# Peer layer of a decoder block: experts numbered by two halves of six bits, gates spread in four square tiles of the array, output in two row tiles

## The diff under test

An expert's number is split into two halves of six bits instead of seven and five. One compare (`hot`, 1024 elements) makes both one-hots. The tokens of a group are told apart by parity: even tokens take the lower 64 partitions of hidden values and gates, odd tokens the upper 64. The product of the one-hots uses four 64x64 tiles of the array, two row tiles (token tile) by two column tiles (parity), into two banks, 16 tokens of each tile at a time, 8 double steps a group. The hidden layer has matmuls of 128 columns instead of 256, twice as many. The output contracts over 64 partitions in two row tiles, one for each parity, into two banks, with the up table in SBUF twice. The transposes of x move to a bank of the scores; residuals are loaded into the output's own buffer.

```diff
             HK = NH * K
             GROUPS = TILES // 2
+            H2 = P // 2
             NQ = 16
             TQ = P // NQ
-            CL = 32
-            RING = 4
-            SPARE = 2
-            dnT = se("dnT", [P, CC, CL, P])
-            up = se("up", [P, CL, C])
-            gelh = se("gelh", [P, 2, CL, 2, P])
-            hot_hi = se("hot_hi", [P, RING + SPARE, TQ, P])
-            hot_lo = se("hot_lo", [P, RING + SPARE, TQ, 2 * CL])
-            offs = se("offs", [P, 2 * CL])
-            x2_res = se("x2_res", [P, 2, 2, C])
+            NA = NQ // 2
+            LQ = NK // NQ
+            SLOTS = 4
+            dnT = se("dnT", [P, CC, NK // 2, P])
+            up = se("up", [P, NK, C])
+            gelh = se("gelh", [P, 2, NK, P])
+            hot = se("hot", [P, SLOTS, 2, TQ, NK])
...
-            pick = se("pick", [P, 2, HK, K])
-            half_key = se("half_key", [P, 2, HK])
-            upper = se("upper", [P, HK])
+            pick1 = se("pick1", [P, HK, K])
+            pick = pair[:, :, :, :].rearrange("p h a b -> p (h a) b"), pick1[:, :, :]
...
-            ps_xT = bank[2][:, :].rearrange("p (k a t) -> p k a t", k=CC, a=2)
+            ps_xT = bank[0][:, :].rearrange("p (k n) -> p k n", k=CC)
             ps_vals = bank[2][:, 0:3 * P].rearrange("p (v t) -> p v t", v=3)
-            ps_h = [bank[3 + i][:, :].rearrange("p (c n) -> p c n", c=2) for i in range(2)]
+            ps_h = [bank[3 + i][:, :].rearrange("p (l m) -> p l m", l=LQ) for i in range(2)]
             ps_a = [bank[5 + i] for i in range(2)]
-            ps_out = bank[7][:, :].rearrange("p (a c) -> p a c", a=2)
+            ps_out = bank[7][:, 0:C], bank[2][:, 0:C]
...
+            resg = x2_d.rearrange("(g m e) c -> g m e c", e=2, m=P)
+            outg = out_d.rearrange("(g m e) c -> g m e c", e=2, m=P)
+            rows_d = table_d[0:NK * NK].rearrange("(h l) w -> h l w", l=NK)
+            by_parity = table_d[0:NK * NK].rearrange("(h j b) w -> b h j w", b=2, j=NK // 2)
...
+                def load_res(g):
+                    if later(g, 1):
+                        sp.wait_ge(y_out, 16 * g)
+                    sp.dma_start(yo[:, :, :], one(resg, g)).then_inc(res_in, 16)
...
                 for i in range(4):
                     some = slice(8 * i, 8 * (i + 1))
-                    sp.dma_start(dn[:, some, :], rows_d[:, some, 0:C]).then_inc(dn_in[i], 16)
-                sp.dma_start(up[:, :, :], rows_d[:, :, C:2 * C]).then_inc(up_in, 16)
-                load_res(0, 0)
+                    for b in range(2):
+                        sp.dma_start(dn[half(b), some, :], by_parity[b][:, some, 0:C]).then_inc(dn_in[i], 16)
+                for c in range(2):
+                    sp.dma_start(up[half(c), :, :], rows_d[:, :, C:2 * C]).then_inc(up_in, 16)
...
-                    pool.tensor_tensor(hot_lo[:, slot(q)], hot_lo[:, slot(q)],
-                                       valsT[:, par, 2, TQ * q:TQ * (q + 1), None].to_broadcast([P, TQ, 2 * CL]),
+                    lo = hot[:, q % SLOTS, 1]
+                    pool.tensor_tensor(lo, lo, valsT[:, par, 2, TQ * q:TQ * (q + 1), None].to_broadcast([P, TQ, NK]),
                                        ALU.mult).then_inc(gated_ready, 1)
...
+                        pe.wait_ge(scores_read, 2 * g)
                         pe.wait_ge(x2T_ready, g)
                         pe.wait_ge(xn_ready, g)
                     for k in range(CC):
                         for a in range(2):
-                            mm = pe.transpose(ps_xT[:, k, a, :], x2_tile[:, par, a, k * P:(k + 1) * P], ident[:, :])
+                            mm = pe.transpose(ps_xT[:, k, a * P:(a + 1) * P], x2_tile[:, par, a, k * P:(k + 1) * P],
+                                              ident[:, :])
                     mm.then_inc(xT_mm, 1)
 
                 def score(g, a):
                     pe.wait_ge(xn_ready, g + 1)
+                    pe.wait_ge(x2T_ready, g + 1)
...
-                    for c in range(2):
+                    for i in range(LQ):
+                        lo = LQ * q + i
                         for k in range(CC):
-                            for half in range(2):
-                                rows = slice(half * P // 2, (half + 1) * P // 2)
-                                mm = pe.matmul(ps_h[q % 2][rows, c, :], dnT[:, k, 2 * q + c, rows],
-                                               x2T[:, k, :, :].rearrange("p a t -> p (a t)"),
+                            for c in range(2):
+                                mm = pe.matmul(ps_h[q % 2][half(c), i, :], dnT[:, k, lo // 2, half(lo % 2)], x2T[:, k, c, :],
                                                start=(k == 0), stop=(k == CC - 1))
                     mm.then_inc(h_mm, 1)
 
-                def coefs(g, q):
-
-                    pe.wait_ge(gated_ready, g * NQ + (q + 1))
-                    if later(g, 1) or q >= 2:
-                        pe.wait_ge(coef_ready, g * NQ + (q - 1))
-                    for t in range(TQ):
-                        for half in range(2):
-                            rows = slice(half * P // 2, (half + 1) * P // 2)
-                            mm = pe.matmul(ps_a[q % 2][rows, t * 2 * CL:(t + 1) * 2 * CL], hot_hi[:, slot(q), t, rows],
-                                           hot_lo[:, slot(q), t, :], start=True, stop=True)
+                def coefs(g, n):
+
+                    pe.wait_ge(gated_ready, g * NQ + 2 * (n + 1))
+                    if later(g, 1) or n:
+                        pe.wait_ge(coef_ready, g * NA + n)
+                    rest(pe, pe_rests)
+                    for t in range(2 * TQ // 2):
+                        for a in range(2):
+                            for c in range(2):
+                                at = 2 * t + c
+                                q = 2 * n + at // TQ
+                                mm = pe.matmul(ps_a[a][half(c), t * NK:(t + 1) * NK],
+                                               hot[half(a), q % SLOTS, 0, at % TQ, :], hot[half(a), q % SLOTS, 1, at % TQ, :],
+                                               start=True, stop=True)
                     mm.then_inc(a_mm, 1)
 
-                def output(g, par, a, some):
+                def output(g, par, some):
                     if some[0] == 0:
-                        pe.wait_ge(coef_ready, NQ * (g + 1))
-                        if a == 0 and later(g, 1):
+                        pe.wait_ge(coef_ready, NA * (g + 1))
+                        if within(g, 1):
+                            pe.wait_ge(valsT_ready, g + 2)
+                        if later(g, 1):
                             pe.wait_ge(sum3_done, g)
-                    for c in some:
-                        mm = pe.matmul(ps_out[:, a, :], gelh[:, par, c, a, :], up[:, c, :],
-                                       start=(c == 0), stop=(c == CL - 1))
-                    if some[-1] == CL - 1:
+                    for lo in some:
+                        for c in range(2):
+                            mm = pe.matmul(ps_out[c], gelh[half(c), par, lo, :], up[half(c), lo, :],
+                                           start=(lo == 0), stop=(lo == NK - 1))
+                    if some[-1] == NK - 1:
                         mm.then_inc(out_mm, 1)
...
                 def step(g, par):
-                    for q in range(NQ):
-                        coefs(g, q)
-                        if q == 10 and within(g, 1):
+                    for n in range(NA):
+                        coefs(g, n)
+                        if n == 5 and within(g, 1):
                             turn_vals(g + 1)
-                        if q == NQ - 1 and within(g, 2):
+                        if n == NA - 1 and within(g, 2):
                             turn(g + 2, par)
                         if within(g, 1):
-                            hidden(g + 1, q)
+                            hidden(g + 1, 2 * n)
+                            hidden(g + 1, 2 * n + 1)
+                    output(g, par, range(0, 8))
                     if within(g, 2):
                         score(g + 2, 0)
-                    output(g, par, 0, range(0, CL // 2))
+                    output(g, par, range(8, 24))
                     if within(g, 2):
                         score(g + 2, 1)
-                    output(g, par, 0, range(CL // 2, CL))
-                    output(g, par, 1, range(0, CL))
+                    output(g, par, range(24, NK))
...
-                    act.activation(x2T[:, :, :, :], ps_xT[:, :, :, :], ACT.Copy).then_inc(x2T_ready, 1)
+                    act.activation(x2T[:, :, :, :].rearrange("p k c m -> p k m c"),
+                                   ps_xT.rearrange("p k (m c) -> p k m c", c=2), ACT.Copy).then_inc(x2T_ready, 1)
...
-                    for p in range(2):
-                        dve.tensor_reduce(half_key[:, p, :], pick[:, p], AX.X, ALU.add)
-                    dve.drain()
```

(176 more changed lines are left out.)

15 lines of the change are left out of this document (6 added, 9 removed).

## The program it belongs to

```python
# b, s = 32, 256 (8192 tokens); C = 256; NH = 8 heads; K = 8; NK = 64 keys in each half
xn = batch_norm(x)                                          # over all tokens
q = (xn @ w_q.T).reshape(b, s, 2, NH, KD).transpose(2, 0, 1, 3, 4)
sim = einsum('pbnhd,hkpd->pbnhk', q, keys_p)
scores, idx = top_k(sim, K)
all_scores = (scores[0][..., :, None] + scores[1][..., None, :]).reshape(b, s, NH, K * K)
all_idx = (idx[0][..., :, None] * NK + idx[1][..., None, :]).reshape(b, s, NH, K * K)
sc, pk = top_k(all_scores, K)
indices = take_along_axis(all_idx, pk, axis=-1)             # 64 experts of 4096 for each token
hmid = einsum('bnd,bnhkd->bnhk', x, down[indices])
hmid = sigmoid(sc) * gelu(hmid)
x = layernorm(x + einsum('bnhk,bnhkd->bnd', hmid, up[indices]))
```

## The kernel as it stood

| | |
|---|---|
| time, median of 3 runs | 3133.74 us (3131.16 to 3136.03) |
| profiled execution | 3132.27 us, span 3130.5 us, mean granted TensorE clock 0.95 |
| PE (TensorE matmul) busy | 2819.5 us (90%), 30820 records |
| PEld (TensorE weight load) busy | 2202.5 us (70%) |
| DVE (VectorE) busy | 2729.4 us (87%), 8214 instructions |
| ACT (ScalarE) busy | 734.9 us (23%) |
| POOL (GpSimd) busy | 601.6 us (19%) |
| DMA | 93.85 MB, 30 GB/s |

### Profiler output for the unedited kernel

The page is one execution under the profiler, slowest core; times in us unless marked ns, Lnnn a source line. Parts: engine busy times, 40 slices in busy tenths (PEclk is TensorE's granted clock), DMA queues, the critical chain, the costliest instruction groups (busy, mean ns, idle before and its releaser), DMA issues. The chain is left out here.

```text
span 3130.5 us, 81576 instructions
## 1 busy us (share of the span) xinstructions
PE 2819.5 (90%) x30820; PEld 2202.5 (70%) x30820; DVE 2729.4 (87%) x8214; ACT 734.9 (23%) x1302; POOL 601.6 (19%) x604
## 2 busy tenths in 40 slices
PE   7960057699999999999999999999999999999997
PEld 5850045477777777777777777777777777777776
DVE  5667866799999999999999999999999999999975
ACT  4730035212222222222222222222222222222210
POOL 1320000122222222222222222222222222222221
PEclk9975579799999999999999999999999999999998
DMA  5550036100000000000000000000000000000000
GB/s 173 174 152 0 0 96 205 35 2 12 12 12 12 12 12 12 12 12 12 12 12 12 12 12 12 12 12 12 12 12 12 12 12 12 12 12 12 8 9 8
DMA packets 88572, 93.85 MB, mean 30 GB/s; under 512 B 6109, under 2 KB 86910, under 8 KB 88062
## 3 DMA queue, kind: packets, MB, share of 16 engines
q1 hardware_dynamic: 88206, 88.74, 9.2%
HBM read 60.94 MB, written 27.79 MB: 28 GB/s over the span
## 5 line engine op out<-in xcount | busy, mean ns | idle before, releaser
L970 POOL TENSOR_TENSOR hot_lo<-hot_lo,valsT 128x512 f32<-128x512 f32 x512 | 537.8, 1050 | 2350.4 <-DVE hot_lo L1227 2350.4
L1020 PE MATMUL bank<-x2T,dnT 128*64 128x256 f32 x8192 | 974.2, 381 | 0.4 <-ACT gelh L1122 0.4
L1043 PE MATMUL bank<-up,gelh 128*128 128x256 f32 x4096 | 894.4, 379 | 2.8 <-DVE gelh L1238 2.8
L1043 PEld LDWEIGHTS bank<-up,gelh 128*128 128x128 f32 x4096 | 779.4, 190 | 133.4 <-issue 28.7
L1225 DVE TENSOR_TENSOR hot_hi<-iota,valsT 128x1024 f32<-128x1024 f32 x512 | 830.4, 1622 | 15.7 <-ACT valsT L1117 15.7
L1020 PEld LDWEIGHTS bank<-x2T,dnT 128*64 128x64 f32 x8192 | 550.7, 138 | 232.6 <-issue 12.6
L1033 PEld LDWEIGHTS bank<-hot_lo,hot_hi 128*64 128x64 f32 x16384 | 569.3, 140 | 106.7 <-issue 40.0
L1033 PE MATMUL bank<-hot_lo,hot_hi 128*64 128x64 f32 x16384 | 574.5, 224 | 26.7 <-DVE gelh L1238 26.7
L1122 ACT ACTIVATE gelh<-bank 128x512 f32<-128x512 f32 x512 | 305.6, 597 | 812.8 <-PE bank L1020 812.1
L1238 DVE TENSOR_TENSOR gelh<-bank,gelh 128x512 f32<-128x512 f32 x512 | 347.8, 680 | 33.7 <-issue 24.3
L1227 DVE TENSOR_TENSOR hot_lo<-offs,valsT 128x512 f32<-128x512 f32 x512 | 352.1, 688 | 0.0
(11 more groups left out here) (146 smaller groups left out, 1941.3 us busy)
## 6 DMA issues: line engine op xcount, KB each, us to landing
x_scratch<-x_sb SPq DMA_DIRECT2D x64, 256.0 KB, 2.2
xT_sb<-in_xT SPq DMA_DIRECT2D x32, 256.0 KB, 2.8
x_sb<-in_x SPq DMA_DIRECT2D x32, 256.0 KB, 2.9
x_again<-x_scratch SPq DMA_DIRECT2D x32, 256.0 KB, 2.8
x_tile<-x_scratch SPq DMA_DIRECT2D x32, 256.0 KB, 3.3
x_res<-x_scratch SPq DMA_DIRECT2D x32, 256.0 KB, 3.5
out_y<-yo SPq DMA_DIRECT2D x32, 256.0 KB, 2.2
gelh<-in_table SPq DMA_DIRECT2D x4, 1024.0 KB, 9.8
```

What stands on the lines that cost most here:

```text
L970: pool.tensor_tensor(hot_lo[:, slot(q)], hot_lo[:, slot(q)], valsT[:, par, 2, TQ * q:TQ * (q + 1), None].to_broadcast([P, TQ, 2 * CL]), AL ...
L1020: mm = pe.matmul(ps_h[q % 2][rows, c, :], dnT[:, k, 2 * q + c, rows], x2T[:, k, :, :].rearrange("p a t -> p (a t)"), start=(k == 0), stop= ...
L1043: mm = pe.matmul(ps_out[:, a, :], gelh[:, par, c, a, :], up[:, c, :], start=(c == 0), stop=(c == CL - 1))
```

## Forecast, written ahead of the run

VectorE's chain was taken to bound the kernel after the change, at about 75.5 us a group. 31 groups times 3 us, plus about 10 us in the last group, less a few us at the start, gave 3045 us, range 2985 to 3195.

## On the chip

Change in run time: -3.6%.

The kernel after takes 3021.09 us (median of 4 runs, 3019.6 to 3025.89), the kernel before 3134.76 us: ratio 0.9642, 95% interval [0.9625, 0.9659], 114 us or 3.6% less. The prediction was 3045 us.

A forecast was written before the change was run, and what follows sets the result against it.

The forecast's parts named there:

- TensorE has no gap before the change: Kernel before, where the change acts: TensorE runs without gaps, a step every 2.66 us, about 79 us a group of 256 tokens.
- Two row tiles run side by side as two column tiles do: Hidden layer and output: TensorE streams as many columns as before, if row tiles pair; 256-column records take 108 ns, not 216.
- The gates' 15 us a group become 7.5, less 2 to 3 us for changes of tile shape: Gates' products on TensorE: four tiles at a time instead of two; 2 to 3 us lost to 16 shape changes.
- TensorE would need 73 us, VectorE 75.5 us, so VectorE decides: Each group after the change: VectorE's chain, about 75.5 us, was claimed to set the time over TensorE's 73 us.
- VectorE's wait for the first score: VectorE in each group: the wait grows from 2.16 to some 7 us, behind two hidden blocks and an eighth of the output.
- the price of the compare that makes the one-hots, 1.7 us: VectorE's remaining work: 2 x 1.7 us in each of 8 double steps, part of its 68 us a group.
- Normalization, put at 3.7 us: VectorE's remaining work in each group: normalization takes 3.7 us of the 68 us.
- A few us at the start for 4 MB more: Start of the kernel: 4 MB more to load costs a few us, subtracted from the gain.
- About 10 us in the last group, whose steps are VectorE's alone: Last group: a gain of about 10 us, since VectorE alone sets its steps.
- 31 x 3 = 93: Main term of the gain: 31 groups, each 3 us shorter.

## Review

### Why the prediction of the direction was right, and why it was 24 us too high

**The main cause.** The 114 us come from TensorE's products of the one-hots (the gates), which run in four 64x64 tiles of the array at a time instead of in two of 128x64. 64 records took 1.09 us instead of 1.86, 8 times a group, 6.2 us. The hidden layer and the output became longer, by 1.5 and 0.5 us a group. With the same products in an order that leaves only two tiles side by side, 64 records took 1.84 us and the changed kernel 3209.29 us, 188 us more than with four. VectorE's smaller work is not the cause: 11 us a group taken from it in the kernel before left the period as it was. The Trainium skill says under "TensorEngine Tiling (Array Packing)", Tiling Modes, that different tiles can load weights and multiply in parallel; these runs agree, 17 ns against 29 ns a record, where the order of the instructions lets neighbours fall on different row tiles.

**"TensorE has no gap before the change": right.** It was busy in 78.76 of 78.76 us of a group's period. Taking 11 us a group from VectorE alone, in the kernel before, left the period at 78.76 us and moved the time by 12 us, in the first and last groups.

**"Two row tiles run side by side as two column tiles do": right.** The output's records cost 110 ns each; put in blocks of one row tile they cost 212 ns, and the kernel took 3867.31 us, 733 us more than the kernel before instead of 114 us less.

**"The gates' 15 us a group become 7.5, less 2 to 3 us for changes of tile shape": nearly right.** The gates went from 14.9 us (16 x 0.93) to 8.7 us (8 x 1.09). What is left above half is 1.3 us, and the hidden layer became 1.5 us longer (8 x 0.19): 2.8 us together. That is the price forecast for the changes of shape, but how much of it is the change of tile shape and how much the hidden layer's doubled number of weight loads was not separated. The same Trainium skill page, Key Properties, says that changing the tiling mode drains TensorE; no run separates that drain, and the 2.8 us are the most that 16 changes cost here. The output became another 0.5 us longer (28.2 against 27.7 us), which the prediction had at nothing.

**"TensorE would need 73 us, VectorE 75.5 us, so VectorE decides": wrong.** TensorE decides, with 74.44 us and no gap. The 73 us were a little low: 16 steps of 2.66 us, 28 us of output and 7.3 us of scores add up to 77.9 us before the change, where the period was 78.76, as TensorE's short transposes (two of 0.5 to 0.6 us) were left out. VectorE's wait for the first score was sized well, 7 us against 7.93 measured; its work was not, 68 us against 58.35 busy. The step that failed is the price of the compare that makes the one-hots, 1.7 us: 16 of them were put at 27.2 us a group and took 20.3. Normalization, put at 3.7 us, took 2.6, and some 2 us are short gaps in the routing that busy time leaves out. In the kernel before the compare took 1.78 us as a rule, but 1.22 us where no operation of GpSimd was under way: from 1000 to 1400 us the 63 that began beside one took 1.5 us or more, and the 22 that did not took 1.2. The price read where VectorE was full was carried into a schedule in which it is not. With most of the other, smaller compare taken out of the kernel before, the mean of this one fell from 1622 to 1302 ns. Two stretches of the kernel before show both:

```profile
1547.95 1.22 DVE L1225 TENSOR_TENSOR hot_hi<-iota,valsT 128x1024 f32<-128x1024 f32 x1
...
1576.80 1.04 POOL L970 TENSOR_TENSOR hot_lo<-hot_lo,valsT 128x512 f32<-128x512 f32 x1 [1.86 <-DVE hot_lo L1227]
1577.14 1.78 DVE L1225 TENSOR_TENSOR hot_hi<-iota,valsT 128x1024 f32<-128x1024 f32 x1
```

In the kernel after two compares stand together and take 1.18 us each in most double steps (3.0 us for the pair where it begins beside GpSimd), and GpSimd's two multiplications, which were 1.04 us each, take 2.86 us for both, as the first one starts while a compare runs. In those double steps the wait moved to the engine that has time: GpSimd is busy 22.9 of 74.4 us. With compares added that lengthened VectorE's busy time by 7.0 us a group, the changed kernel was 18 us slower; a deciding VectorE would have made it about 217 us slower (31 x 7.0), or 149 us at the 4.8 us that were planned. The Trainium skill, "GPSIMD Engine Reference", Specifications, lists SBUF interfaces that GpSimd shares with VectorE, with contention for VectorE's operations that have two SBUF inputs; the trace agrees: the compare has two and takes 1.22 or 1.78 us, while the product into the hidden values, which has one in PSUM, takes 0.68 us in the kernel before with GpSimd's operation under way and without.

**"A few us at the start for 4 MB more": too small in words.** It was 12.9 us to the first gates, and 4.0 us more at the end; the 3045 us had left 14 us for it. Not the bytes alone but the rate moved: while the tables were loaded the kernel before reached about 350 GB/s and the kernel after about 210. In it the hidden layer of group 0 starts 7.2 us later. Of these, 3.7 us are TensorE's longer wait for the down table (2.75 and 1.38 us in two gaps among the table's transposes, against 0.47), and 2.0 us had been lost before the transposes began. It then runs 5.5 us longer, with gaps called issue of 0.74 and 2.42 us while the loads still run, and its last 113 records take 70 ns each instead of 56, at a granted clock of 0.81. That the slower loads are the cause of these was not tried.

**"About 10 us in the last group, whose steps are VectorE's alone": too large.** They gained 5.7 us. In the kernel before they took 40.6 us and not 16 x 2.9 = 46, as one-hots made ahead served the first three steps (96 records in one piece); in the kernel after TensorE waits there for GpSimd, 2.1 to 4.9 us at a time, behind VectorE's compares.

**The sum.** Groups 0 to 30 gained 123.6 us where 31 x 3 = 93 was forecast, the last group 5.7 instead of 10, and start and end cost 16.9 instead of the 14 that 3045 us imply: 30.6 - 4.3 - 2.9 = 23.4 of the 24 us. That the number came this close is in part luck: the period of 75.5 us forecast for VectorE lies 0.6 us from the 74.88 that TensorE sets.

### What to carry to other kernels

Where matmuls are small in both dimensions, spread them over the array's tiles and alternate the tiles from one instruction to the next: the same instructions cost 17 or 29 ns, or 110 or 212 ns, by order alone. (The row tiles wrote different PSUM banks in all these runs.) Before crediting a change with the work that it takes from a busy engine, take some of it away and look at the period: VectorE was busy in 93% of each period, and 11 us less of its work changed the period by nothing. An operation's duration read in a crowded stretch is that of the crowding; when the change makes room, take the shortest duration of the same form as the lower bound.

### What the runs showed of the hardware that was not expected

- Four 64x64 tiles gave 1.69 times the rate of two (1.09 against 1.84 us for 64 records of 64 columns), not twice. The Trainium skill, "TensorEngine Tiling (Array Packing)", Instruction Overhead, gives about 60 cycles of overhead for each matmul, which at 2.4 GHz is an estimate of 25 ns. The measured 17 ns a record, each with its weight load, is below that; the measurement decides, and the figure is not a floor for records in different tiles. Counted by `pe.matmul`, which is two records here, it is 34 ns and not below.
- VectorE and GpSimd slow each other, and it is the one that comes second that gets longer: the compare goes from 1.22 to 1.78 us beside a multiplication of 1.04 us, or a pair of multiplications from 2.1 to 2.86 us beside the compare.
- The last output ran at a granted clock of 0.70 at first in the kernel after and at 0.50 throughout where its row tiles stood in blocks, both after the last group's steps, in which TensorE was busy for 14.3 of 35 us (14.7 of 35 with the blocks); in the kernel before it was busy for 26.2 of 41 us there, and the last output had 1.00. The levels 0.50 and 1.00 are 1.2 and 2.4 GHz.
- The tables' loads ran at 350 GB/s into 128 partitions and at about 210 GB/s in halves of 64. These are the DMA views from 525 to 600 us, before and then after; whether the 64 partitions are the cause was not tried:

```profile
GB/s 35 288 351 359 355 346 348 349 348 348 350 348 348 347 351 290 31 0 0 0 0 0 0 9 0 0 0 0 0 0 28 112 0 0 0 0 0 4 0 9
```

```profile
GB/s 14 271 211 226 224 214 224 228 223 220 216 227 227 208 204 206 204 205 209 205 198 202 206 227 202 206 203 206 206 201 205 203 206 215 206 194 0 0 0 0
```
